# Graph network kernel: an attention block's fold and result move into the next block, ScalarE's loop is unrolled six times

### Which function is being tuned?

```python
def _L0_gnn_ref(feat, beta, src, dst):
    norm = jnp.maximum(jnp.linalg.norm(feat, axis=-1, keepdims=True), EPS)
    norm_h = feat / norm
    cos = jnp.sum(norm_h[src] * norm_h[dst], axis=-1)
    e = beta[0] * cos
    m = jax.ops.segment_max(e, dst, num_segments=N)
    m = jnp.where(jnp.isfinite(m), m, 0.0)
    p = jnp.exp(e - m[dst])
    s = jax.ops.segment_sum(p, dst, num_segments=N)
    p = p / s[dst]
    return jax.ops.segment_sum(feat[src] * p[:, None], dst, num_segments=N)
...
x = x + _L0_gnn_ref(h, L0_gnn_beta, src, dst)
```

### What does the change do?

The copy of the accumulator stays at the end of a block. TensorE's fold of block b is issued behind the first transpose, counts and scores of the next turn, and VectorE's division and addition behind the first counted and masked of the next block. The first block is peeled off the loops of TensorE and VectorE, since it has no result to finish. ScalarE's loop of 24 turns becomes 4 turns of 6 blocks each, so that the warm activation (an exponential of one column at the top of the loop) runs 4 times instead of 24.

```diff
--- before.py
+++ after.py
@@ -584,7 +584,7 @@
         def sem(name):
             return ctx.enter_context(nc.semaphore(f"atte_{name}"))
 
-        BANDS, ODD = 3, 64
+        BANDS, ODD, ROUND = 3, 64, 6
         pen = sb("pen", [P, 2, BANK], BF16)
         pT = sb("pT", [P, 2, BANK], F32)
         q = sb("query", [P, P], F32)
@@ -686,23 +686,36 @@
                                             start=h < 2, stop=h >= NB - 2)
                 if n == NC - 1:
                     last.then_inc(s_oT, 1)
-                    take(pe, s_oT_copied)
-                    nc.tensor.matmul(ps_o[:, P:P + D + 1], oT[:, :], fold[:, :], start=True, stop=True).then_inc(s_o, 1)
-
-            for n in range(NC):
-                ahead(n, 0)
-            with pe.Fori(0, NB - 1) as b:
+
+            def folded():
+
+                take(pe, s_oT_copied)
+                nc.tensor.matmul(ps_o[:, P:P + D + 1], oT[:, :], fold[:, :], start=True, stop=True).then_inc(s_o, 1)
+
+            def scored_and_weighed(b, first):
+
                 for n in range(NC):
                     turn(n)
                     ahead(n, b + 1)
                     if n:
                         weigh(n - 1)
+                    elif not first:
+                        folded()
                 weigh(NC - 1)
+
+            for n in range(NC):
+                ahead(n, 0)
+            scored_and_weighed(0, True)
+            with pe.Fori(1, NB - 1) as b:
+                scored_and_weighed(b, False)
             for n in range(NC):
                 turn(n)
                 if n:
                     weigh(n - 1)
+                else:
+                    folded()
             weigh(NC - 1)
+            folded()
 
         @block.scalar
         def _(act):
@@ -723,15 +736,17 @@
             query(0)
             for n in range(NC):
                 mask(n, 0)
-            with act.Fori(0, NB - 1) as b:
+            with act.Fori(0, (NB - 1) // ROUND) as g:
                 nc.scalar.activation(warm[:, :], m.big[:, :], ACT.Exp, scale=0.0)
-                take(act, s_neg)
-                exps(0)
-                query(b + 1)
-                for n in range(NC):
-                    if n + 1 < NC:
-                        exps(n + 1)
-                    mask(n, b + 1)
+                for k in range(ROUND):
+                    b = g * ROUND + (k + 1)
+                    take(act, s_neg)
+                    exps(0)
+                    query(b)
+                    for n in range(NC):
+                        if n + 1 < NC:
+                            exps(n + 1)
+                        mask(n, b)
             take(act, s_neg)
             for n in range(NC):
                 exps(n)
@@ -765,11 +780,14 @@
                                 ps_e[n % 2][:, 0:w].rearrange("p (k c) -> p k c", c=P),
                                 m.adjT[:, c // P:(c + w) // P, bass.ds(b * P, P)], ALU.mult).then_inc(s_p, 1)
 
-            def result(b):
-
-                to = m.x[:, bass.ds(b, 1), :].squeeze(1)
+            def copied():
+
                 take(dve, s_oT)
                 v.tensor_copy(oT[:, :], ps_o[0:ODD + D + 1, 0:P]).then_inc(s_oT_copied, 1)
+
+            def result(b):
+
+                to = m.x[:, bass.ds(b, 1), :].squeeze(1)
                 take(dve, s_o)
                 run(v.tensor_scalar(den[:, :], ps_o[:, P + D:P + D + 1], 0.5, None, ALU.max))
                 run(v.reciprocal(den[:, :], den[:, :]))
@@ -785,14 +803,25 @@
             for n in range(NC):
                 masked(n)
             maxima()
-            with dve.Fori(0, NB - 1) as b:
+
+            def counted_and_masked(b, first):
+
                 for n in range(NC):
                     counted(n, b)
                     masked(n)
+                    if n == 0 and not first:
+                        result(b - 1)
                 maxima()
-                result(b)
+                copied()
+
+            counted_and_masked(0, True)
+            with dve.Fori(1, NB - 1) as b:
+                counted_and_masked(b, False)
             for n in range(NC):
                 counted(n, NB - 1)
+                if n == 0:
+                    result(NB - 2)
+            copied()
             result(NB - 1)
```

More of the change, by code:

```diff
@@ L766, in counted @@
                                 m.adjT[:, c // P:(c + w) // P, bass.ds(b * P, P)], ALU.mult).then_inc(s_p, 1)
+            def copied():
+                take(dve, s_oT)
+                v.tensor_copy(oT[:, :], ps_o[0:ODD + D + 1, 0:P]).then_inc(s_oT_copied, 1)
             def result(b):
                 to = m.x[:, bass.ds(b, 1), :].squeeze(1)
-                take(dve, s_oT)
-                v.tensor_copy(oT[:, :], ps_o[0:ODD + D + 1, 0:P]).then_inc(s_oT_copied, 1)
                 take(dve, s_o)
```

### What did one profiled run look like?

One profiled execution on the slowest core, in us unless ns is written; L12 is line 12 of the kernel. 1 busy time (PEld: TensorE's weight loads), 2 busy tenths in 40 slices (PEclk: granted clock), 3 DMA queues, 4 the chain that ended last, 5 costly groups with the idle time before them and its releaser, 6 DMA issues. The chain is left out here.

```text
span 4389.7 us, 61670 instructions
## 1 busy us (share of the span) xinstructions
PE 3054.0 (70%) x12623; PEld 1670.4 (38%) x12624; DVE 2211.4 (50%) x5706; ACT 808.7 (18%) x2034; POOL 2620.6 (60%) x2752
## 2 busy tenths in 40 slices
PE   1067777588867878887888869998555556655557
PEld 0022222255523333333333326665444444444444
DVE  7799999766655566655555551222222222222221
ACT  2011111167721111111111110000111111111111
POOL 0066767666237677767767757630576777776661
PEclk9599999899989889988888879998555555555555
DMA  7010110011000000000000001100222221122331
GB/s 272 0 32 23 23 23 22 22 24 23 7 13 16 16 16 16 16 16 16 16 16 16 16 14 24 24 10 0 39 37 36 37 37 38 38 35 36 36 36 12
DMA packets 280900, 126.09 MB, mean 29 GB/s; under 512 B 210638, under 2 KB 264398, under 8 KB 278606
## 3 DMA queue, kind: packets, MB, share of 16 engines
q0 software_dynamic: 80800, 56.75, 8.1%
q1 hardware_dynamic: 200078, 69.07, 6.8%
HBM read 82.08 MB, written 42.31 MB: 28 GB/s over the span
## 5 line engine op out<-in xcount | busy, mean ns | idle before, releaser
L891 POOL DMA_INDIRECT conv_feat<-features,conv_src x861 | 939.3, 1091 | 388.0 <-issue 246.7
L936 PE MATMUL conv_ps_agg<-room 128*128 128x512 f32 x1722 | 963.6, 687 | 254.5 <-PEq L75 244.9
L1299 POOL DMA_INDIRECT edge_half<-half_rows,edge_idx x880 | 846.6, 962 | 364.3 <-issue 260.0
L919 DVE TENSOR_TENSOR room<-conv_feat,conv_sh 128x512 f32<-128x512 f32 x861 | 597.7, 694 | 411.3 <-DVEq L75 312.2
L936 PEld LDWEIGHTS conv_ps_agg<-room 128*128 128x128 f32 x1722 | 331.9, 215 | 867.6 <-issue 860.4
L538 PE MATMUL adja_ps<-adja_hot_key,adja_hot_low 128*128 128x512 bf16 x2000 | 455.0, 351 | 284.7 <-PEq L75 257.6
L1378 PE MATMUL edge_ps_s<-edge_hid,edge_hot 128*128 128x64 f32 x1760 | 415.3, 418 | 263.3 <-PEq L75 263.3
L1378 PEld LDWEIGHTS edge_ps_s<-edge_hid,edge_hot 128*128 128x128 f32 x1760 | 406.1, 330 | 358.7 <-issue 343.3
L484 POOL DMA_INDIRECT sorted_edges<-adja_pay,adja_place x416 | 418.3, 1006 | 185.5 <-issue 97.6
L528 DVE TENSOR_SCALAR adja_hot_key<-room 128x800 bf16<-128x800 int16 x1000 | 496.3, 496 | 0.0
L1334 DVE TENSOR_TENSOR edge_pre<-edge_ps_h,edge_half 128x256 f32<-128x256 f32 x220 | 93.3, 424 | 746.1 <-DMA edge_half<-half_rows,edge_idx 635.8
(11 more groups left out here) (281 smaller groups left out, 2849.2 us busy)
## 6 DMA issues: line engine op xcount, KB each, us to landing
sorted_edges<-setu_blank SPq DMA_DIRECT2D x16, 1258.0 KB, 22.7
edge_pay<-sorted_edges SPq DMA_DIRECT2D x222, 68.0 KB, 2.0
edge_half<-half_rows,edge_idx POOLq DMA_INDIRECT x880, 2.4
conv_feat<-features,conv_src POOLq DMA_INDIRECT x861, 2.4
adja_pay<-pay_in SPq DMA_DIRECT2D x104, 68.0 KB
sorted_edges<-adja_pay,adja_place POOLq DMA_INDIRECT x416
harmonics<-setu_sh SPq DMA_DIRECT2D x1, 6272.0 KB, 16.7
conv_sh<-harmonics SPq DMA_DIRECT2D x123, 32.0 KB
```

The source lines that it names most:

```text
L891: pool.indirect_dma_start(feat[:, j, :], None, a.h, bass.IndirectOffsetOnAxis(src[:, j:j + 1], 0)).then_inc(s_feat[j], 16)
L919: v.tensor_tensor(msg[:, k, :].rearrange("p (i k) -> p i k", k=NSH), feat[:, j, :].unsqueeze(2).to_broadcast([P, D, NSH]), sh[:, j, :].uns ...
L936: nc.tensor.matmul(ps_agg[:, :], hot[:, j, :], msg[:, j, :], start=first, stop=True, skip_group_check=True).then_inc(s_edge_free, 1)
L1299: pool.indirect_dma_start(half[:, q, j, :], None, a.half, bass.IndirectOffsetOnAxis(idx[:, q, j:j + 1], 0)).then_inc(s_half[q], 16)
```

### How long did it take before?

| | before |
|---|---|
| median of 3 runs | 4404.57 us (4398.57 to 4451.37) |
| the profiled execution's own time | 4391.81 us |
| its span in the profile | 4389.7 us |
| TensorE busy | 3054.0 us (70%) |
| TensorE weight loads busy | 1670.4 us (38%) |
| VectorE busy | 2211.4 us (50%) |
| ScalarE busy | 808.7 us (18%) |
| GpSimd busy | 2620.6 us (60%) |
| mean granted TensorE clock | 0.780 |

### What was predicted before the run?

A chain of waits around each attention block was taken as the bound, no engine being full. 20 x 0.9 + 4 x 1.3 = 23 us, less about 2, taken as 17 us slower, gave 4421 us, range 4392 to 4440.

### Did it help?

The edit cost 0.6% of the run time.

| | before | after |
|---|---|---|
| median | 4399.52 us (22 runs) | 4428.4 us (22 runs) |
| ratio, 95% interval | | 1.006 (1.0046 to 1.0074) |
| profiled execution's own time | 4391.81 us | 4422.78 us |
| span in the profile | 4389.7 us | 4421.0 us |
| ScalarE busy | 808.7 us | 781.1 us |

What follows compares the result with a forecast made beforehand.

Steps and rivals of the forecast that it cites:

- The table load: ScalarE in attention: without load and branch, the first exponential starts 0.42 us earlier in 20 of 24 turns, 8 us at most.
- The release: TensorE's first weighting waits for the accumulator, freed behind the moved result: it starts at about 961.95 us, not 961.02.
- The sum: Attention blocks: growth of 23 us in all, less about 2 us for the first block, taken as 17 us.
- The blocks that keep the load: Attention blocks of the four ScalarE turns that still load the exponential table: each grows by about 1.3 us.
- The strongest way to end not slower: Attention blocks: release in time for the first weighting, result in VectorE's gaps, 0.42 us a turn kept; about 4395 us.

### Why was the prediction right, and where its sizes were off?

The prediction was that the kernel gets 17 us slower, since the result (VectorE's division and addition), moved behind the first mask of the next block, frees the accumulator late for the first weigh (TensorE's first product into it). The medians lie 28.9 us apart, the ratio of 1.006 is 26 us. The way foreseen is what happened, and it is the main cause. Times within a block are counted from the start of its maxima (VectorE's last reduction ahead of the exponentials). With the result's place and the late release the first weigh starts at 5.38 us instead of 4.29, the second scores (TensorE's scores of the next block's chunks 3 to 5) are late by the same 1.09 us, and so is every usual block's end; 24 blocks take 26.3 us more.

Two kernels show what the result's place costs by itself. Both have ScalarE's loop unrolled and TensorE's fold (the product that joins the accumulator's two halves) at the block's end. With the result at the block's end too, the first weigh starts at 4.13 us and a block takes 13.87 us; with the result behind the first mask of the next block it starts at 5.51 us and a block takes 15.26 us, 1.39 us more. The unrolling, 0.17 us a block, and the fold's new place, 0.13 us, give back a part. Releasing the accumulator early by a copy in the changed kernel brings the first weigh to 4.59 us and the block from 15.13 to 14.71 us. Taking the result's three operations out of the way of the second count (VectorE's product of the second chunk's exponentials with the edge counts) as well brings the block to 14.34 us, and the kernel can then not be told from the one before (ratio 0.9991, interval 0.9956 to 1.0025), though its usual block is still 0.30 us longer.

**The table load.** It was said that unrolling lets the first exponential start 0.42 us sooner after the maxima in the blocks that lose the load. Measured: 0.44 us (0.29 after them instead of 0.73). How much of it reaches the block's end depends on the fold. With the fold and the result moved, 0.42 us of it did: a usual block takes 15.55 us with the loop not unrolled and 15.13 with it unrolled. With the unrolling alone the kernel took 4388.96 us, a ratio of 0.9981 (0.9968 to 0.9994), but a usual block became only 0.17 us shorter, as the fold ahead of the first transpose held TensorE past the end of the exponential. The Trainium skill puts a switch of function sets at about 2.66 us, a load of about 1283 ns and a drain of about 1380 ns ("ScalarE: Activation LUTs", section "What ACT_TABLE_LOAD costs"). The trace agrees with the load, 1.28 us, but shows no drain around it, in a loop that loads once a turn and so always the same set: the activation ahead of the load ends at 956.04, the load starts at 956.06, and the warm activation at 957.35. For this loop the measurement decides, and even the load held the first exponential back by only 0.44 us, since most of it hid behind the work ahead of the maxima. ScalarE's rows ahead of the load and behind it, in the kernel before:

```profile
955.67 0.37 ACT L716 ACTIVATE atte_pen<-atte_ps_a,big 128x128 bf16<-128x128 f32 x1 [0.60 <-ACTq L75]
...
957.35 0.20 ACT L727 ACTIVATE atte_warm<-big 128x1 f32<-128x1 f32 x1
```

**The release.** The first weigh was put at 5.22 us after the maxima and came at 5.38. The result itself ended about where it was put, 4.93 us after the maxima instead of 4.97. The mis-sized term is the hand-over: first weigh and second count follow 0.44 us behind the result's last operation, where 0.25 us had been allowed. So a block grew by 1.09 us, not by 0.9.

**The sum.** The growth of all blocks came to 21 us and was cut to 17, "since part may hide in the waits of VectorE". That step failed: nothing hid. The waits of VectorE before the second scores are not free time, as TensorE's chain through the first weigh sets those scores: 24 usual blocks at 1.09 us more are 26.2 us, and the trace has 26.3. The 2 us taken off for the first block, which has no result to carry, were not there either: from the first maxima to the second, the changed kernel takes 16.9 us, the kernel before 16.5, both with a lowered TensorE clock (0.79 and 0.80 on average).

**The blocks that keep the load.** Four of ScalarE's 24 turns still load the table; each was priced at 1.3 us above before. With the move and a load in every block, a usual block takes 15.55 us, 1.51 more than before: the late exponential and the late release add up in full. In the changed kernel itself the four took 16.9, 17.0, 17.4 and 18.5 us, with TensorE's granted clock at 0.72 to 0.80 on average; the prediction had no such fall of the clock. That the total is still so near to 24 x 1.09 us is luck: the kernel before has six blocks with a lowered clock too, and what the slow blocks take above the usual ones happens to be 10.3 us in the profile before and 10.6 after.

**The strongest way to end not slower** wanted the release in time for the first weigh and the result in VectorE's gaps. The changed kernel does neither; with the early release built in, and the result in a gap of VectorE behind the fourth count, the kernel took 4402.66 us beside 4400.84 us before.

### What carries over to other kernels?

Work moved from the end of one block into the next takes its releases with it: look for the semaphore that the moved work gives back, and for what the in-order engine that waits for it has queued behind that wait. Idle time of an engine is a place for moved work only if its end is not what the critical chain waits for; here the result fitted in the shadow of the exponentials, and cost 1.39 us a block once the first weigh had to wait for it. If such work must move, give back the shared buffer first, by a short copy (0.19 us here), and do the rest where the engine waits for a later chain.

### What did the runs show of the hardware?

A kernel can lose more than its blocks' usual growth, through TensorE's clock. With the table load in every block and the move in place, which took 4459.99 us, TensorE waits 1.52 us ahead of its first transpose in each usual block, and its clock fell to half for a part of 15 of the 24 blocks. One of them and the usual block behind it, in windows of TensorE (us, busy us, granted clock, DMA share, GB/s):

```profile
983.50:986.50 3.00, 1.48 (x12) 0.78 0.15 35
986.50:989.50 3.00, 3.00 (x11) 0.50 0.05 12
989.50:992.50 3.00, 2.62 (x19) 0.50 0.16 35
...
1001.90:1017.40 15.50, 11.87 (x117) 1.00 0.10 22
```

The clock falls within the first window, in which TensorE worked 1.48 of 3 us, is at 0.50, the lower of the two levels (1.2 GHz), in the two behind it, where TensorE has hardly a gap, and at 1.00 in the next block. The 15 blocks took 36.7 us above usual ones, 26 more than the slow blocks in the changed kernel, and more than the 9.8 us that the 24 usual blocks grew by with the loads. The wait alone does not decide it, as the blocks between had the same wait at full clock, and the profiled execution of the unrolling alone, 4406.68 us beside a median of 4388.96, had 12 slow blocks, 11 of them without such a wait. A table load does not decide it either: in the changed kernel all four blocks with a load had a lowered clock, but with the early release by a copy three of the four ran at a granted clock of 1.00, and took 15.19 us, 0.48 more than the usual 14.71. What sets off a dip stays open.
